# Delta stage with 64-token chunks, two batches on the partitions, and a solve for every pair

### What does this kernel compute?

```python
q = l2norm(silu(conv(x @ Wq))) * 128 ** -0.5
k = l2norm(silu(conv(x @ Wk)))
v = silu(conv(x @ Wv))
beta, g = sigmoid(x @ W_b), -exp(A_log) * softplus(x @ W_a + dt_bias)
for t in range(512):              # S: (batch, head, 128, 128)
    S = S * exp(g_t)
    delta = (v_t - k_t @ S) * beta_t
    S = S + outer(k_t, delta)
    o_t = q_t @ S
o = rms_norm(o * silu(x @ W_z)) * norm_weight @ W_out
```

### Which lines change?

Pairs now have eight chunks of 64 tokens, and the two batches lie above each other on the partitions, so that products of the two use halves of the array. GpSimd solves every pair's blocks by itself, column by column from the last, on 128 rows of a quarter of a block each. One doubling gives the 64x64 inverse, which is multiplied into the keys ahead of the scan; a scan step is then `grow` and `recall`, with VectorE between them. The decay matrix and its loads are gone; decays enter as scales of rows. Keys of pair `it` are projected together with the values of pair `it - 2`. ScalarE computes SiLU itself instead of through Tanh. The lines that set the order follow; those that the change takes out are not shown.

```diff
+    KEYS, TOKENS, GRAMS, SCALES, HEADS = 4, 3, 3, 4, 3
+    SOLVED, SCANNED = 2, 3
...
                 def weights_of(h):
                     if h >= 2:
+                        for s in range(S):
+                            sp.wait_ge(*pe_key[s].now(2 * (h - 2) + 1, "did"))
+                            sp.wait_ge(*pe_value[s].now(2 * (h - 2) + 1, "did"))
+                        sp.wait_ge(*pe_gate.now(h - 2, "z"))
+                    sp.dma_start(weights[h % 2][:, :, :, :].rearrange("p c j n -> p (c j n)"), A["qkvz"][h]).then_inc(w_in[h % 2], 16)
...
                 def grams_of(i):
+                    sp.wait_ge(*dve_gram.now(i, "did"))
                     if i >= 2:
+                        sp.wait_ge(blocks_in_did[i % 2], 16 * GROUPS * (i // 2))
                     for n in range(NB):
+                        rows, cols = slice(n * Z0, (n + 1) * Z0), slice(n % 2 * Z0, (n % 2 + 1) * Z0)
+                        sp.dma_start(grams[i % 2, n].rearrange("q r n -> r q n"), gram[i % GRAMS][rows, :, cols]).then_inc(grams_out[i % 2], 16)
+                    sp.wait_ge(grams_out[i % 2], 16 * NB * (i // 2 + 1))
+                    sp.wait_ge(*pool_solve.now(i - 1, "column1"))
+                    for q in range(GROUPS):
+                        sp.dma_start(blocks_in[q * BLOCKS:(q + 1) * BLOCKS, :, :], grams[i % 2].rearrange("k q r n -> (k q) r n")) \
+                            .then_inc(blocks_in_did[i % 2], 16)
+
+                def inverses_of(i):
+
+                    sp.wait_ge(*pool_solve.now(i, "column1"))
+                    if i >= 2:
+                        sp.wait_ge(t_in[i % 2], 16 * NB * (i // 2))
+                    for q in range(GROUPS):
+                        sp.dma_start(inverses[i % 2].rearrange("k c (m q) n -> q (k c) m n", q=GROUPS)[q], blocks_inv[q * BLOCKS:(q + 1) * BLOCKS, :, :]) \
+                            .then_inc(inverses_out[i % 2], 16)
+                    sp.wait_ge(inverses_out[i % 2], 16 * GROUPS * (i // 2 + 1))
+                    sp.wait_ge(*pe_keys_inv.now(i - 2, "half1"))
+                    sp.wait_ge(*pe_own.now(i - 2, "inner"))
                     if i < 2:
                         sp.wait_ge(*pool_pre.now(0, f"zero{i}"))
                     for n in range(NB):
...
+                for it in range(PAIRS + 1):
+                    if has(it - 1):
+                        inverses_of(it - 1)
+                    if it % 2 == 0 and 2 <= it // 2 + 1 - 1 < H:
+                        weights_of(it // 2)
                     if has(it):
                         grams_of(it)
...
+                        if which == K:
                             pe.wait_ge(w_in[h % 2], 16 * (h // 2 + 1))
+                            pe.wait_ge(*dve_value[s].now(i - SOLVED - 1, "tap3"))
+                            if s == 0 and i:
+                                pe.wait_ge(*(act_gate.now(i // 2 - 1, "silu") if i % 2 == 0 else dve_query.now(i // 2, "tap3")))
+                        else:
+                            pe.wait_ge(*dve_key[s].now(some(i + SOLVED), "tap3"))
+                    for c in (2 * half, 2 * half + 1):
+                        mm = pe.matmul(project_bank[s][:, :], weights[h % 2][:, c, which, :], x_t[:, c, S * bp + s, :],
                                        start=c == 0, stop=c == KT - 1)
...
+                    if half:
+                        mm.then_inc(*did[s].step("did"))
+
+                def turn_k(i, h):
+                    if h == 0:
+                        for s in range(S):
+                            pe.wait_ge(*act_key[s].now(i, "silu"))
+                        pe.wait_ge(*act_turn_v.now(i - SOLVED - 1, "half0"))
+                    else:
+                        pe.wait_ge(*dve_double.now(i - SOLVED, "both"))
+                        pe.wait_ge(*act_turn_v.now(i - SOLVED - 1, "half1"))
+                    for n in range(4):
+                        mm = pe.transpose(turn_bank[h][:, n * P:(n + 1) * P], k_feat[i % KEYS][:, 4 * h + n, :, :].rearrange("p s t -> p (s t)"), ident)
+                    mm.then_inc(*pe_turn_k.step(f"half{h}"))
+
+                def grams_of(i):
+                    pe.wait_ge(*dve_gram.now(i - 1, "did"))
+                    if i % 2 == 0:
+                        pe.wait_ge(*dve_query.now(i // 2 - 1, "norms"))
+                    for n in range(N64):
+                        for s in range(S):
+                            keys = k_feat[i % KEYS][:, n, s, :]
+                            mm = pe.matmul(gram_bank[unit(s), n * OWN:(n + 1) * OWN], keys, keys, start=True, stop=True)
+                    mm.then_inc(*pe_gram.step("did"))
+
+                def double_left(i):
+
+                    pe.wait_ge(*dve_double.now(i, "turned"))
+                    pe.wait_ge(*act_turn_v.now(i - 1, "half1"))
+                    for n in range(N64):
+                        for s in range(S):
+                            mm = pe.matmul(double_bank[left(s), n * Z0:(n + 1) * Z0], gram[i % GRAMS][right(s), n, 0:Z0],
+                                           t_turned[right(s), n, :], start=True, stop=True)
+                    mm.then_inc(*pe_double.step("left"))
+
+                def double_both(i):
+
+                    pe.wait_ge(*act_double.now(i, "left"))
+                    for n in range(N64):
+                        for s in range(S):
+                            mm = pe.matmul(double_bank[right(s), (N64 + n) * Z0:(N64 + n + 1) * Z0], y[left(s), n, :],
+                                           t_low[i % 2][left(s), n, 0:Z0], start=True, stop=True)
+                    mm.then_inc(*pe_double.step("both"))
+
+                def invert_keys(i, h):
+
+                    pe.wait_ge(*dve_double.now(i, "both"))
+                    pe.wait_ge(*act_turn_k.now(some(i + SOLVED), f"half{h}"))
+                    for n in range(4):
+                        for s in range(S):
+                            mm = pe.matmul(turn_bank[h][unit(s), n * P:(n + 1) * P], t_low[i % 2][unit(s), 4 * h + n, :],
+                                           k_tok[i % TOKENS][unit(s), 4 * h + n, :], start=True, stop=True)
+                    mm.then_inc(*pe_keys_inv.step(f"half{h}"))
+
+                def turn_v(i, h):
+                    if h == 0:
+                        for s in range(S):
+                            pe.wait_ge(*act_value[s].now(i, "silu"))
+                    pe.wait_ge(*act_keys_inv.now(i, f"half{h}"))
+                    for n in range(4):
+                        mm = pe.transpose(turn_bank[h][:, n * P:(n + 1) * P], v_feat[:, 4 * h + n, :, :].rearrange("p s t -> p (s t)"), ident)
+                    mm.then_inc(*pe_turn_v.step(f"half{h}"))
+
+                def grow(i, c):
+                    if c:
+                        pe.wait_ge(*dve_scan.now(i, f"rhs{c}"))
+                    else:
+                        pe.wait_ge(*dve_scan.now(i - 1, f"state{LAST}"))
+                        pe.wait_ge(*act_keys_inv.now(i, "half1"))
+                        pe.wait_ge(*act_turn_v.now(i, "half1"))
+                    new = rhs if c else v_tok[i % 2][:, 0, :]
+                    for s in range(S):
+                        mm = pe.matmul(grow_bank[s][:, 0:P], keys_inv[i % 2][unit(s), c, :], new[unit(s), :], start=True, stop=True)
+                    mm.then_inc(*pe_scan.step(f"grow{c}"))
+
+                def recall(i, c):
+                    pe.wait_ge(*dve_scan.now(i, f"state{c}"))
+                    for s in range(S):
+                        mm = pe.matmul(seen[unit(s), :], k_feat[i % KEYS][:, c, s, :], state[s][:, :], start=True, stop=True)
+                    mm.then_inc(*pe_scan.step(f"seen{c}"))
+
...
+                for it in range(PAIRS + SCANNED):
+                    a, n, r = it, it - SOLVED, it - SCANNED
+
+                    def keys(s, half):
                         if has(a):
+                            project(a, s, K, half, pe_key)
+
+                    def values(s, half):
+                        if has(n):
+                            project(n, s, V, half, pe_value)
+
+                    def scan(step, c):
+                        if has(r):
+                            step(r, c)
+
+                    keys(0, 0)
+                    scan(grow, 0)
+                    keys(0, 1)
+                    scan(recall, 1)
                     if it == 0:
                         decay_sums()
+                    keys(1, 0)
+                    scan(grow, 1)
+                    keys(1, 1)
+                    scan(recall, 2)
+                    if has(n):
+                        double_left(n)
+                    scan(grow, 2)
+                    values(0, 0)
+                    scan(recall, 3)
+                    values(0, 1)
+                    scan(grow, 3)
+                    if has(n):
+                        double_both(n)
+                    scan(recall, 4)
+                    values(1, 0)
+                    scan(grow, 4)
                     if has(a):
```

(233 more changed lines are left out.)

851 lines of the change are left out of this document (250 added, 601 removed).

### Where does the old version spend its time?

The page is one execution under the profiler, slowest core; times in us unless marked ns, Lnnn a source line. Parts: engine busy times, 40 slices in busy tenths (PEclk is TensorE's granted clock), DMA queues, the critical chain, the costliest instruction groups (busy, mean ns, idle before and its releaser), DMA issues. The chain is left out here.

```text
span 2539.1 us, 41332 instructions; the slowest of 8 cores (2378.4 to 2539.1 us)
## 1 busy us (share of the span) xinstructions
PE 1908.3 (75%) x11560; PEld 1164.1 (46%) x11560; DVE 1370.0 (54%) x2878; ACT 1080.3 (43%) x2612; POOL 847.7 (33%) x1512
## 2 busy tenths in 40 slices
PE   7999788883666567677677677868777788876784
PEld 3444344332333244445445454545555556555462
DVE  0544566775677555455546455646555566653225
ACT  1111167564666454344435344435444455542212
POOL 1111011102666504334443533544353345443000
PEclk9999899887887788788879788889888899885797
DMA  6000051100000012432221333234333232134610
GB/s 188 17 17 1 17 166 34 34 22 16 1 1 1 1 49 38 50 44 26 46 45 21 45 47 25 46 46 49 23 48 45 47 29 47 31 36 84 196 41 9
DMA packets 174445, 109.78 MB, mean 43 GB/s; under 512 B 110736, under 2 KB 153104, under 8 KB 170896
## 3 DMA queue, kind: packets, MB, share of 16 engines
q1 hardware_dynamic: 172496, 97.43, 22.5%
q10 hardware_dynamic: 1728, 9.71, 1.2%
HBM read 97.52 MB, written 9.04 MB: 42 GB/s over the span
## 5 line engine op out<-in xcount | busy, mean ns | idle before, releaser
L1439 PE MATMUL bank<-da_x_t,da_weights 128*128 128x512 f32 x1024 | 526.0, 641 | 15.6 <-issue 14.1
L1848 POOL TENSOR_SCALAR da_diff<-da_diff,da_cum 128x128 f32<-128x128 f32 x256 | 182.1, 728 | 525.8 <-DMA da_diff<-da_decay_sums 525.7
L1439 PEld LDWEIGHTS bank<-da_x_t,da_weights 128*128 128x128 f32 x1024 | 189.4, 205 | 162.7 <-issue 160.1
L1873 POOL TENSOR_TENSOR da_outer_product<-da_blocks_inv,da_blocks_in 128x126 f32<-128x126 f32 (+22 forms) x496 | 188.6, 380 | 186.2 <-DMA da_blocks_in<-da_grams 118.1
L1877 POOL TENSOR_TENSOR da_blocks_inv<-da_blocks_inv,da_outer_product 128x126 f32<-128x126 f32 (+22 forms) x496 | 192.7, 389 | 71.9 <-POOL da_outer_product L1873 1.3
L1941 DVE SCALAR_TENSOR_TENSOR da_v_feat<-bank,da_taps,da_v_feat 128x511 f32<-128x511 f32 (+2 forms) x192 | 143.2, 746 | 45.5 <-ACT da_v_feat L1676 31.3
L1941 DVE SCALAR_TENSOR_TENSOR da_k_feat<-bank,da_taps,da_k_feat 128x511 f32<-128x511 f32 (+2 forms) x192 | 143.5, 747 | 31.1 <-ACT da_k_feat L1676 16.8
L1485 PE MATMUL bank<-da_t,x_tok 32*32 32x32 f32 (+1 forms) x1536 | 74.8, 217 | 97.5 <-DVE da_t L1984 67.8
L1501 PE MATMUL bank<-da_u,da_y 32*32 32x32 f32 (+1 forms) x1536 | 82.6, 217 | 72.0 <-issue 69.1
L852 PE MATMUL bank<-w_tern,tf_xq_t 128*128 128x352 bf16 x512 | 104.3, 365 | 40.1 <-DVE tf_h L1038 40.1
L1731 ACT ACTIVATE da_rest<-bank,da_scales 128x128 f32<-128x128 f32 x192 | 62.0, 372 | 142.8 <-PE bank L1521 142.1
(11 more groups left out here) (342 smaller groups left out, 4208.0 us busy)
## 6 DMA issues: line engine op xcount, KB each, us to landing
da_weights<-qkvz_dram SPq DMA_DIRECT2D x16, 1024.0 KB, 7.0
da_diff<-da_decay_sums SPq DMA_DIRECT2D x32, 512.0 KB, 24.3
da_blocks_in<-da_grams SPq DMA_DIRECT2D x32, 256.0 KB, 4.7
raw<-gate_t_dram ACTq DMA_DIRECT2D x4, 1408.0 KB, 15.1
la_x_t<-x_t_dram SPq DMA_DIRECT2D x4, 1024.0 KB, 10.5
x_tok<-x_dram SPq DMA_DIRECT2D x1, 4096.0 KB, 30.7
xa_ctx_tok<-ctx_dram SPq DMA_DIRECT2D x16, 256.0 KB, 2.9
xa_ctx_t<-ctx_tiles_dram SPq DMA_DIRECT2D x16, 256.0 KB, 2.6
```

The lines of the kernel that those rows point to most:

```text
L1439: mm = pe.matmul(project_bank[s][:, :], weights[h % 2][:, c, K + n, :], x_t[:, c, b, :], start=c == 0, stop=c == KT - 1)
L1848: did = pool.tensor_scalar(diff[i % 2][:, s, c, :], diff[i % 2][:, s, c, :], chunk_of(i, s, c, cum), 0.0, ALU.subtract, ALU.min)
L1873: pool.tensor_tensor(product, blocks_inv[:, 0:m, j:j + 1].to_broadcast(shape), blocks_in[:, j:j + 1, after].to_broadcast(shape), ALU.mult) \
```

### How long did it take before?

| | |
|---|---|
| Median of 3 runs | 2571.33 us (2524.07 to 2578.49) |
| The profiled execution, span of its slowest core | 2539.1 us |
| Its other cores | 2378.4 to 2522.4 us |
| PE busy | 1908.3 us (75%) |
| DVE busy | 1370.0 us (54%) |
| ACT busy | 1080.3 us (43%) |
| POOL busy | 847.7 us (33%) |
| 2000 to 2200 us, all inside the delta stage | PE 161.85, DVE 117.48, ACT 98.27, POOL 87.23 us busy, granted clock 0.89 |

### Did it help?

Run time went up by 19.5%.

The changed kernel takes 3045.84 us (median of 5 runs, 2993.80 to 3090.48); run beside it, the kernel before takes 2578.49 us (5 runs, 2524.07 to 2632.87). The ratio is 1.195, with a 95% interval of 1.163 to 1.227; it leaves out runs that were longer at a lower granted clock on some cores (what stays of the changed kernel is 2993.80 and 3003.26 us), and so is not the 1.181 of the medians. The profiled execution spans 2992.3 us against 2539.1.

The account below looks back on a forecast made before the run. Waits in series bound the delta stage: 14 gaps of 82 us and 17 of about 44 make 1896 instead of 1318 us; 578 and some 15 on top of 2571 give 3165 us, range 3050 to 3290.

Parts of the forecast that it names:

- chain of waits: Delta stage: GpSimd's solve, SyncE's transfers of the inverses and late weights stand in series between Gram writes; 578 us more.
- the base: Kernel before, delta stage: 32 sets of Gram blocks asked for between 938.9 and 2256.5 us, 42.5 us apart.
- the way to the other side: Weights arrive unnoticed, so a pace of about 39 us and 2460 us total; faster by over 2% had chance 0.02.
- Weights behind a solve: SyncE issues a head's weights behind pair 2h-1's inverses; TensorE waits about 49 us from that pair's Gram, for 14 heads.
- late projection of the values: Value projection runs two iterations late, so a head's weights are free only near the end of iteration 2h-1.
- long gap: Time between Gram writes of pairs 2h-1 and 2h, including the wait for weights: 82 us, paid by fourteen heads.
- The ring: From one Gram write through GpSimd's solve and SyncE's inverse transfers to the next: 27 + 9 + 6 + 1, about 43 us.
- The ends of the stage: Time before the first and after the last Gram write: about alike, with some 15 us for longer preparation.
- the old pace: Spacing of Gram block sets in the kernel before, 42.5 us; the new loop was called hardly more.

### Why was the prediction right, and where its sizes were off?

It was forecast that a chain of waits, not arithmetic, would make the kernel slower: 3165 us, with 3050 to 3290 as the range. The median is 3046 us, 4 us under the lower end of that range and 467 us more than the kernel before in the same session, where 594 more were forecast. The mechanism was right, and most of its terms were somewhat too large; two readings beside it, of the base and of the way to the other side, were not borne out.

- **Weights behind a solve.** The claim was that SyncE asks for the weights of head h only after the inverses of pair 2h-1, that TensorE's first instruction of iteration 2h needs them, and that 14 heads pay for it. The profile of the changed kernel shows exactly 14 waits, 596.3 us in all, the longest 44.1. This is the main cause of the slowdown, and it is shown: with the two calls in SyncE's list exchanged and nothing else, the kernel took 2520.6 us; between the profiled executions the waits fell by 472.5 us and the span by 471.8. The prediction also gave the late projection of the values as a reason. It keeps the buffer from being refilled a whole head ahead, as the kernel before did, but does not force this order: with the calls exchanged, its last use ended at 1564.7 us, and TensorE ran out of work only at 1575.1. What it costs by itself was not tested.
- **The size of a long gap.** 82 us between the Gram writes of pairs 2h-1 and 2h were forecast, 77.8 measured in the mean. In one such gap (78.0 us) it took 7.9 us from the Gram write to the first operation of the solve (9 were forecast), 26.4 for the solve (27), 6.3 for the inverses out and back up to the weights' request (6), 5.4 for request and landing (7.4) and 32.0 from the first projection to the next Gram write (32 to 34). The landing had been read as 7.0 us from the slowest core before, and was 5.2 in the changed kernel. It was 6.2 with the weights asked for earlier, where there are no broadcasts either, so their absence alone does not explain it. Fourteen times 4.2 us is 59 us of the miss.
- **The ring.** Gram blocks out and back, the solve, the inverses out and back, then the next Gram write: for the other 17 gaps 44 us were forecast, 40.4 measured, 61 us of the miss. That GpSimd's solve stands in series in them was tested with the last 15 columns of the substitution left out, which made the solve 12.4 us shorter: the long gaps fell to 64.9 us, the other 17 to 36.5, and the profiled span by 245 us. 14 of those 17 stopped at about 38 us, where TensorE's own list sets the pace.
- **The ends of the stage.** 15 us more of preparation were forecast and 4.1 measured (first Gram write at 943.0 instead of 938.9), and what follows the last Gram write became 11.4 us shorter (271.2 instead of 282.6) where no change was forecast. With the two terms above, 59 + 61 + 11 + 11 = 142 us, against the 141 by which the forecast of 594 exceeds the 453 of the profiled executions.
- **The base.** The ring was called hardly more than the old pace, 42.5 us a pair. That is the pace of the slowest core before; in the same execution core 7 went at 36.9. The 512 KB broadcasts of the decays landed there in 16.3 us instead of 24.3, which fits as a cause but was not tested. The cores of the changed kernel end within 9.1 us of each other, so what the change costs depends on the run of the kernel before that it is set against: 453 us between the profiled executions, but 570 between the shortest run of the changed kernel, 2993.8 us, and the shortest of the kernel before, 2423.4. The late weights explain 472 us; whether the rest of the rewrite costs anything stays open.
- **The way to the other side.** It was said that if the weights came unnoticed, the kernel would end at 2460 us with a pace of 39 us. With the weights asked for earlier it took 2520.6 us: a pace of 42.0 us, as 14 waits of 9 us were left. Only with the last 15 columns of the solve left out as well did it reach 2451.5 us, a pace of 39.9. So with this order mended the rewrite gains nothing that is clear: 2520.6 us lies 26 us under the kernel before's median of 2546.2 in that session and 97 us over its shortest run of 2423.4, although VectorE and ScalarE have 171 and 201 us less to do.

### What carries over to other kernels?

When a change delays the last use of a double-buffered tile, look at every place in the transfer list from which its refill is now issued: a prefetch that stands behind a wait for a long computation is no prefetch. Here it made TensorE wait 43 us a head, and exchanging two calls gave back 34 of them. The Trainium skill has the rule for transfers in general ("DMA: Bandwidth & Descriptors", Rules for kernel authors: issue early, wait late), and the 472.5 us that the earlier issue gave back agree. A wait that the profile puts down to a transfer is read together with the time at which the transfer was asked for: here the landing was 5.2 us of a 43 us wait, and leaving out 12.4 us of the solve shortened the wait for weights by 15 us. And where the cores of a kernel differ, as here before the change (36.6 to 42.5 us a pair), a pace read from the slowest of them is no firm base for a forecast.

### What did the runs show of the hardware?

- After each wait for weights TensorE starts at the low clock: in the changed kernel the four matmul instructions after 43.3 us of idling took 3.75 us at a granted clock of 0.50, which is the 1.2 GHz level, and the same four later on 1.98 us at 0.99, about 2.4 GHz. That is 1.8 us a restart. The same 3.75 us follow an idle time of only 9.7 us in the kernel with the weights asked for earlier (row below, whose granted clock is 0.50 too), so mending the order did not give them back. The Trainium skill ("TensorE: Matmul & The Clock Gate", Part 1: The HAM clock gate) describes these two levels and puts them down to how busy the array has been; the rows after long idling agree.

```profile
1584.80 3.75 PE L1374 MATMUL bank<-da_x_t,da_weights 128*128 128x512 f32 x4 [9.72 <-DMA da_weights<-qkvz_dram]
```

Four windows of the changed kernel: from:to, us, then busy us (instructions) of PE, PEld, DVE, ACT and POOL, granted clock, DMA share, GB/s.

```profile
1540.00:1570.00 30.00, 0.00 (x0) 0.00 (x0) 0.00 (x0) 0.00 (x0) 17.20 (x62) 0.50 0.07 17
1581.70:1585.40 3.70, 3.64 (x4) 1.18 (x4) 0.00 (x0) 0.00 (x0) 0.00 (x0) 0.50 0.00 0
1586.20:1604.00 17.80, 15.95 (x118) 7.18 (x116) 10.82 (x23) 4.07 (x7) 0.00 (x0) 0.99 0.00 1
1620.30:1623.60 3.30, 3.30 (x8) 0.96 (x4) 1.17 (x3) 0.66 (x3) 1.21 (x5) 0.58 0.03 5
```

The first row is the wait itself: 30 us in which of the five engines GpSimd alone works. The last was not expected: the granted clock averages 0.58 once more from 1620.3 us on, where TensorE had idled only 1.4 and 0.8 us shortly before. Why is open; no run here tells.

- One power operation of GpSimd on 128x8 elements takes 1.67 us, seven times the addition of the same size ahead of it (0.25 us), in the timeline of the changed kernel:

```profile
1490.72 0.25 POOL L1775 TENSOR_SCALAR da_eps_sums<-da_sums 128x8 f32<-128x8 f32 x1 [38.98 <-ACT da_squared L1649]
1491.12 1.67 POOL L1777 TENSOR_TENSOR da_root<-da_eps_sums,da_power 128x8 f32<-128x8 f32 x1
```
